# Expert layer: low halves of the normed inputs on GpSimd from a full copy by ScalarE, and each norm begun two inner tiles earlier

### What does this kernel compute?

```python
def _layernorm(x, axis=-1, eps=1e-05):
    m = jnp.mean(x, axis=axis, keepdims=True)
    v = jnp.var(x, axis=axis, keepdims=True)
    return (x - m) / jnp.sqrt(v + eps)
...
    def _L0_ffn_ref(x, gate_w, gate_b, rms_w, w1, b1, w2, b2):
        ...
        logits = xf @ gate_w.T + gate_b
        ...
        h = jax.nn.gelu(jnp.einsum('nd,edh->neh', xf, w1) + b1, approximate=False)
        y = jnp.einsum('neh,ehd->ned', h, w2) + b2
        out = (y * norm_g[:, None, None]).sum(axis=1)
        return out.reshape(B, S, D)
...
    x = x + 0.5 * _L0_ffn_ref(_layernorm(x, axis=-1), ...)
    x = x + _L0_attn_ref(_layernorm(x, axis=-1), ...)
    x = x + 0.5 * _L0_ffn_ref(_layernorm(x, axis=-1), ...)
    x = x + 0.5 * _L1_ffn_ref(_layernorm(x, axis=-1), ...)
    x = x + _L1_attn_ref(_layernorm(x, axis=-1), ...)
    x = x + 0.5 * _L1_ffn_ref(_layernorm(x, axis=-1), ...)
```

### What does the change do?

The low halves `y_lo` of the next stage and `z_lo` of the head attention are no longer computed by VectorE from PSUM. ScalarE writes a full float32 copy `turn_full` of the transposed tile after the high half (two more copies of 128x512 for each), and GpSimd subtracts the high half from it, right after its gelu low half of the same inner tile. `turn` is free once ScalarE's four copies are done. `turn_full` is shared by both uses, so each copy waits for the subtraction of the one before. The norm of a stage begins at inner tile 20 in place of 22; the transposes (`NEXT_AT`, five tiles later), the application and the copies move with it, and the tiles where the plan may put a head norm (`Z_HT`) and head projections (`QKV_HT`) end two tiles earlier. VectorE also waits until the norm before has been applied, before it writes the norm's columns again.

```diff
--- before.py
+++ after.py
@@ -365,6 +365,7 @@
         y_lo = sb("y_lo", [P, 2, KD, SEQ], F16)
         z_hi = sb("z_hi", [P, KD, SEQ], F16)
         z_lo = sb("z_lo", [P, KD, SEQ], F16)
+        turn_full = sb("turn_full", [P, KD, SEQ])
         g_full = sb("g_full", [P, GBUF, SEQ])
         g_hi = sb("g_hi", [P, GBUF, SEQ], F16)
         g_lo = sb("g_lo", [P, GBUF, SEQ], F16)
@@ -426,7 +427,7 @@
         GATE_AT = (5, 7)
         GAIN_AT = 9
         LN_PARTS = 2
-        PREP_AT = 22
+        PREP_AT = 20
         NEXT_AT = PREP_AT + 5
         LAG = AHEAD
 
@@ -473,6 +474,12 @@
         norm_at = sorted([(z_slot[b], 0, b) for b in range(BATCH)]
                          + [(n * HID_TILES + PREP_AT, 1, n) for n in range(STAGES - 1)])
 
+        FIRST_SPLIT, SPLIT_STEPS, COPY_STEPS = 2 * KD, 3 * KD, 2 * KD
+
+        def y_split_at(n):
+
+            return FIRST_SPLIT + SPLIT_STEPS * n
+
         def norm_of(kind, which):
 
             return 1 + [(c, w) for _, c, w in norm_at].index((kind, which))
@@ -483,7 +490,7 @@
 
             def up(ht):
                 if ht == 0:
-                    pe.wait_ge(y_split, 4 * (n + 1))
+                    pe.wait_ge(y_split, y_split_at(n))
                 if first and ht % (EXPERT_HID // P) == 0:
                     pe.wait_ge(chunk_tail, 2 * (ht // (EXPERT_HID // P) + 1))
                 if not (first and ht < 4):
@@ -534,10 +541,10 @@
                         pe.wait_ge(normed, TILES * (norm_of(0, b) + 1))
                         pe.wait_ge(*freed)
                         transpose_tiles(pe, y, turn, ident[:, :]).then_inc(z_turned, 1)
-                        freed = (z_split, 4 * (b + 1))
+                        freed = (z_split, SPLIT_STEPS * b + COPY_STEPS)
                     if slot in qkv_slot[b]:
                         t = qkv_slot[b].index(slot)
-                        pe.wait_ge(z_split, 4 * (b + 1))
+                        pe.wait_ge(z_split, SPLIT_STEPS * (b + 1))
                         pe.wait_ge(*freed)
                         for lo, hi, out in ((0, 2 * D, turn[:, 0, :]), (2 * D, QKV, turn[:, 1, 0:D])):
                             for k in range(KD):
@@ -550,7 +557,7 @@
                     pe.wait_ge(normed, TILES * (norm_of(1, n) + 1))
                     pe.wait_ge(*freed)
                     transpose_tiles(pe, y, turn, ident[:, :]).then_inc(y_turned, 1)
-                    freed = (y_split, 4 * (n + 2))
+                    freed = (y_split, y_split_at(n) + COPY_STEPS)
             return freed
 
         def tile_at(t):
@@ -735,6 +742,8 @@
             if part == 0:
                 layernorm_stats(dve, norm_step, x[:, batch, :, :], stats)
             else:
+                if q > 0:
+                    dve.wait_ge(normed, TILES * q)
                 layernorm_columns(dve, norm_step, at, stats, ln_col, var[:, :], rstd[:, :], newton[:, :])
                 dve.wait_ge(norm_step, LN_STEPS * (q + 1) - 1)
                 dve.scalar_tensor_tensor(shift[:, :], ln_col[:, 3, :], -1.0, rstd[:, :], ALU.mult,
@@ -748,14 +757,26 @@
 
         def pool_stage(pool, n):
 
-            first = n == 0
+            odd, first, last_stage = n % 2, n == 0, n == STAGES - 1
             for ht in range(HID_TILES):
                 g = ht % GBUF
+                due = n * HID_TILES + ht - LAG
                 pool.wait_ge(gelu_done, 2 * (n * HID_TILES + ht + 1))
                 if not (first and ht < GBUF):
                     pool.wait_ge(down_done, n * HID_TILES + ht - GBUF + 1)
                 pool.tensor_tensor(g_lo[:, g, :], g_full[:, g, :], g_hi[:, g, :],
                                    ALU.subtract).then_inc(tail_done, 1)
+                for b in range(BATCH):
+                    if due == z_slot[b] + 5:
+                        pool.wait_ge(z_split, SPLIT_STEPS * b + COPY_STEPS)
+                        for k in range(KD):
+                            pool.tensor_tensor(z_lo[:, k, :], turn_full[:, k, :], z_hi[:, k, :],
+                                               ALU.subtract).then_inc(z_split, 1)
+                if ht == NEXT_AT + LAG + 1 and not last_stage:
+                    pool.wait_ge(y_split, y_split_at(n) + COPY_STEPS)
+                    for k in range(KD):
+                        pool.tensor_tensor(y_lo[:, 1 - odd, k, :], turn_full[:, k, :], y_hi[:, 1 - odd, k, :],
+                                           ALU.subtract).then_inc(y_split, 1)
 
         def head_piece(dve, j, i):
 
@@ -813,11 +834,6 @@
                         dve.wait_ge(x_added, TILES * (FIRST_PASS[b] + 1))
                     if z_slot[b] <= slot < z_slot[b] + LN_PARTS:
                         normalise(dve, norm_of(0, b), b, slot - z_slot[b])
-                    if slot == z_slot[b] + 6:
-                        dve.wait_ge(z_split, 4 * b + KD)
-                        for k in range(KD):
-                            dve.tensor_tensor(z_lo[:, k, :], turn[:, k, :], z_hi[:, k, :],
-                                              ALU.subtract).then_inc(z_split, 1)
                     for i in range(PIECES):
                         if slot == piece_slot[b][i]:
                             head_piece(dve, b, i)
@@ -828,12 +844,6 @@
                         dve.wait_ge(head_step, HEAD_STEPS * (BATCH_OF[n + 1] + 1))
                 if not last_stage and PREP_AT <= ht < PREP_AT + LN_PARTS:
                     normalise(dve, norm_of(1, n), BATCH_OF[n + 1], ht - PREP_AT)
-                if not last_stage and ht == NEXT_AT + 2:
-
-                    for k in range(KD):
-                        dve.wait_ge(y_split, 4 * (n + 1) + KD)
-                        dve.tensor_tensor(y_lo[:, 1 - odd, k, :], turn[:, k, :], y_hi[:, 1 - odd, k, :],
-                                          ALU.subtract).then_inc(y_split, 1)
 
         def act_stage(act, n):
             odd, first, last_stage = n % 2, n == 0, n == STAGES - 1
@@ -861,8 +871,10 @@
                         apply_norm(act, norm_of(0, b), b)
                     if due == z_slot[b] + 5:
                         act.wait_ge(z_turned, b + 1)
-                        for k in range(KD):
-                            act.activation(z_hi[:, k, :], turn[:, k, :], ACT.Copy).then_inc(z_split, 1)
+                        act.wait_ge(y_split, y_split_at(z_slot[b] // HID_TILES))
+                        for out in (z_hi, turn_full):
+                            for k in range(KD):
+                                act.activation(out[:, k, :], turn[:, k, :], ACT.Copy).then_inc(z_split, 1)
                     for i in range(2):
                         if due == piece_slot[b][SHIFT_PIECE[i]] + 3:
                             act.wait_ge(head_step, HEAD_STEPS * b + tile_at(HALF * (i + 1) - 1) + 18)
@@ -872,8 +884,11 @@
                     apply_norm(act, norm_of(1, n), BATCH_OF[n + 1])
                 if ht == NEXT_AT + LAG + 1 and not last_stage:
                     act.wait_ge(y_turned, n + 2)
+                    act.wait_ge(z_split, SPLIT_STEPS * sum(z_slot[b] + 6 <= n * HID_TILES + NEXT_AT for b in range(BATCH)))
                     for k in range(KD):
                         act.activation(y_hi[:, 1 - odd, k, :], turn[:, k, :], ACT.Copy).then_inc(y_split, 1)
+                    for k in range(KD):
+                        act.activation(turn_full[:, k, :], turn[:, k, :], ACT.Copy).then_inc(y_split, 1)
 
         small = acc[:, 0, :]
 
@@ -920,7 +935,7 @@
                 pe.wait_ge(normed, TILES)
                 transpose_tiles(pe, y, turn, ident[:, :]).then_inc(y_turned, 1)
                 pe.wait_ge(small_out, SMALL_STEPS)
-                freed = (y_split, 4)
+                freed = (y_split, FIRST_SPLIT)
                 for n in range(STAGES):
                     if n == 1:
                         pe.wait_ge(chunk_tail, len(chunks))
```

### Where does the old version spend its time?

How to read it: one execution, slowest core, us unless ns; L and a number is a source line. 1 busy time by engine, 2 the same in 40 slices (tenths; PEclk the granted TensorE clock), 3 DMA queues, 4 the chain that set the end, 5 groups by cost and what they waited for, 6 DMA issues and landing times. The chain is left out here.

```text
span 2762.3 us, 39915 instructions
## 1 busy us (share of the span) xinstructions
PE 2449.3 (89%) x14385; PEld 1352.4 (49%) x14385; DVE 2003.9 (73%) x3672; ACT 1568.6 (57%) x2345; POOL 1028.0 (37%) x987
## 2 busy tenths in 40 slices
PE   7999999989989998998999868588998998999387
PEld 3444444444444444444444347355665665666266
DVE  4379688897988989598861476667777768767866
ACT  6656454555546455554555342178777778777321
POOL 4434344444434443443544450124344334333200
PEclk9999999999999999999999977799999999999677
DMA  5200000000000000000000020000000000000101
GB/s 177 66 1 1 1 1 1 1 1 1 1 1 1 1 1 1 1 1 1 1 1 1 1 66 1 6 13 16 13 13 14 12 13 14 12 13 8 50 16 61
DMA packets 39397, 41.40 MB, mean 15 GB/s; under 512 B 8452, under 2 KB 35636, under 8 KB 39204
## 3 DMA queue, kind: packets, MB, share of 16 engines
q1 hardware_dynamic: 38228, 36.28, 4.5%
q0 software_dynamic: 976, 2.56, 0.3%
HBM read 25.58 MB, written 4.19 MB: 11 GB/s over the span
## 5 line engine op out<-in xcount | busy, mean ns | idle before, releaser
L757 POOL TENSOR_TENSOR g_lo<-g_full,g_hi 128x512 f16<-128x512 f32 x512 | 668.6, 1309 | 902.1 <-ACT g_hi L849 900.4
L849 ACT ACTIVATE g_full<-hid,b_col 128x512 f32<-128x512 f32 x512 | 351.6, 687 | 561.8 <-PE hid L152 560.3
L150 PE MATMUL hid<-y_hi,w_hi 128*128 128x512 f16 x1024 | 396.5, 387 | 39.5 <-DVE y_lo L835 34.9
L151 PE MATMUL hid<-y_lo,w_hi 128*128 128x512 f16 x1024 | 395.7, 386 | 0.0
L152 PE MATMUL hid<-y_hi,w_lo 128*128 128x512 f16 x1024 | 395.0, 386 | 0.0
L150 PE MATMUL acc<-g_hi,w_hi 128*128 128x512 f16 x1024 | 389.5, 380 | 5.2 <-POOL g_lo L757 5.2
L151 PE MATMUL acc<-g_lo,w_hi 128*128 128x512 f16 x1024 | 389.4, 380 | 0.0
L152 PE MATMUL acc<-g_hi,w_lo 128*128 128x512 f16 x1024 | 389.2, 380 | 0.0
L849 ACT ACTIVATE g_hi<-hid,b_col 128x512 f16<-128x512 f32 x512 | 348.8, 681 | 0.0
L2228 DVE TENSOR_REDUCE mla_m_col<-mla_ps 128x1 f32<-128x512 f32 (+3 forms) x512 | 226.0, 483 | 103.0 <-PE mla_ps L2070 96.2
L2404 POOL TENSOR_TENSOR mla_q_lo<-mla_q_full,mla_q_hi 64x512 f16<-64x512 f32 x128 | 147.4, 1151 | 282.7 <-ACT mla_q_full L2380 277.6
(11 more groups left out here) (376 smaller groups left out, 4977.2 us busy)
## 6 DMA issues: line engine op xcount, KB each, us to landing
latent_stage<-in_L_ffn_w_dram SPq DMA_DIRECT2D x16, 512.0 KB, 4.7
mla_q_hi<-mla_q_hi SPq DMA_DIRECT2D x128, 64.0 KB, 1.9
x<-in_L_attn_x_dram SPq DMA_DIRECT2D x8, 512.0 KB, 8.5
routed_w<-in_L_ffn_w_dram SPq DMA_DIRECT2D x4, 1024.0 KB, 8.4
out_dram<-x SPq DMA_DIRECT2D x8, 512.0 KB, 3.4
mla_sums<-mla_sum_row SPq DMA_DIRECT2D x128, 2.0 KB
latent_stage<-in_L_attn_Wq_dram SPq DMA_DIRECT2D x1, 1024.0 KB, 7.1
latent_stage<-in_L_attn_Wout_dram SPq DMA_DIRECT2D x1, 1024.0 KB, 9.4
```

What stands on the lines that cost most here:

```text
L150: pe.matmul(out, w_hi, v_hi, start=first, stop=False)
L151: pe.matmul(out, w_hi, v_lo, start=False, stop=False)
L757: pool.tensor_tensor(g_lo[:, g, :], g_full[:, g, :], g_hi[:, g, :], ALU.subtract).then_inc(tail_done, 1)
L849: act.activation(out[:, g, :], hid[:, ht % 4, :], ACT.Gelu, bias=b1_col[:, ht:ht + 1], scale=1.0 / WS).then_inc(gelu_done, 1)
```

### How long did it take before?

| | before |
|---|---|
| time, median of 3 runs | 2762.76 us (2761.63 to 2763.59) |
| profiled execution, its own time | 2764.16 us |
| its span | 2762.3 us |
| mean granted TensorE clock | 0.946 |
| busy TensorE / VectorE / ScalarE / GpSimd | 89% / 73% / 57% / 37% of the span |
| expert layer, from the first projection to the last | about 20 to 1586 us |
| in 20 to 1580 us, busy TensorE / VectorE / ScalarE / GpSimd | 1481.5 / 1161.3 / 850.5 / 668.6 us |

### What did the forecast say?

TensorE was taken to bound the kernel in the expert layer (20 to 1586 us); about 62 us gained, less 12 us at GpSimd and 14 us at VectorE, gave -36 us: 2727 us, between 2704 and 2750.

### Did it help?

Faster: a run takes 2.2% less time than it did.

The changed kernel took 2702.4 us (median; 2699.51 to 2704.64) against 2763.18 us before: 60.8 us faster, ratio 0.9779 with a 95% interval of 0.9764 to 0.9794.

The account below looks back on a forecast made before the run.

Parts of the forecast that it names:

- The cause: Expert-layer stage changes: TensorE waits 34.9 us in 8 of 15 for VectorE's low half, queued behind head work.
- the price against the gain: Expert layer: 12 us for late gelu tails on GpSimd and 14 us of returning waits, set against about 62 us gained.
- GpSimd's late gelu tails: GpSimd's next gelu tail up to some 0.5 us late in 15 stages and 8 head norms: 12 us lost.
- waits that would come back at VectorE: Expert layer: part of the gain returns as TensorE's waits for normed rows, taken as 14 us.
- the sum: Expert layer: about 62 us gained, against 12 us at GpSimd and 14 us at VectorE, giving -36 us.
- VectorE's slack: VectorE's 85.2 us of waiting for projections in the kernel before, which a faster TensorE was to use up.
- The gross gain: Stage changes and head projections: 34.9 + 7.7 us of waits and 8 x 2.4 us of slow clock, about 62 us.
- 8 times 2.4 us of slow clock: After stage-change stalls TensorE's granted clock is 0.50, giving away about 2.4 us each, 8 times.
- The rival: Stage changes: earlier norm makes 15 stages wait 3 us more, lose 2.4 us of clock; 81 us, 2794 us; slower 0.07.

### Why was the prediction right in its cause and too small in its size?

**The cause, right.** The prediction said that TensorE waited at 8 of 15 stage changes for the low half of the next input, since VectorE had head attention ahead of it in its queue, and ran at half clock after each stall. That wait is the main cause of the gain of 60.8 us. Before, it was 34.9 us; after, it is gone, but for the first stage. In a kernel with the low halves on GpSimd at their old inner tile (2712.3 us), making TensorE wait again only for VectorE to reach the old place, by a copy of 0.14 us, gave 2750.66 us: 38.3 of the 51.4 us of gain went with the wait alone.

**The step that failed: the price against the gain.** The prediction took off 12 us for GpSimd's late gelu tails and 14 us for waits that would come back at VectorE. TensorE's wait for gelu tails rose from 5.2 to 7.3 us, by 2.1 us in seven short waits, where the sum had 0.5 us at each of 23 places: at one stage change (387 to 391 us) GpSimd had both low halves done 4.4 us before they were needed, and the tail that queued behind them was still in time. The waits that hang on VectorE (for normed rows, and for the transposed tile until VectorE has read the layer's output or the head's values out of it) were 20.3 + 0 + 3.5 = 23.8 us before and 19.8 + 2.2 + 2.6 = 24.6 us after, 0.8 us more and not 14. So 2.9 us stand where 26 were taken off.

**Why little came back at VectorE.** The prediction expected a faster TensorE to use up VectorE's slack. VectorE waited 85.2 us for head projections before and still 75.8 us after. With the earlier start alone, where VectorE keeps its subtractions and TensorE is already 46 us faster, the same three waits are 21.0 + 5.3 + 0.8 = 27.1 us, 3.3 us more than before: most of the 14 us had no ground in this kernel. The rest fits the work that VectorE loses and that the sum did not credit. With 46 subtractions, 37.2 us in all, put back on VectorE, that nobody waits for, the changed kernel took 2718.64 us, 16.2 us more, and VectorE's busy time in the layer rose by 31.3 us (1144.3 to 1175.6). The change itself lowers it by 18.6 us (1162.9 to 1144.3); at 16.2 / 31.3 that is worth an estimated 10 us.

**The gross gain, near in part by luck.** The prediction counted 62 us: 34.9 + 7.7 us of waits and 8 times 2.4 us of slow clock. Both waits went. The clock gave less: TensorE is busy 14.3 us less for the same matmuls, not 19. The 2.4 us were read at one stage change, where 3.72 us of idle time were followed by a granted clock of 0.50, and not every stall cost that: after an equal idle time at another one, TensorE's next 12 matmuls took 2.41 us at a granted clock of 1.00. Both first matmuls of the kernel before, with their durations and the idle time before them, and the window behind the second (us, busy PE, PEld, DVE, ACT, POOL with instructions, granted clock, DMA share, GB/s):

```profile
403.12 0.61 PE L150 MATMUL hid<-y_hi,w_hi 128*128 128x512 f16 x1 [3.72 <-DVE y_lo L835]
...
1202.59 0.39 PE L150 MATMUL hid<-y_hi,w_hi 128*128 128x512 f16 x1 [3.72 <-DVE y_lo L835]
```

```profile
1202.00:1205.00 3.00, 2.41 (x12) 1.12 (x13) 2.93 (x4) 0.90 (x2) 0.00 (x0) 1.00 0.00 0
```

With the wait alone put back TensorE was busy 17.4 us longer, 2.2 us for each of 8 stalls on average. What the clock gave less was made up by a wait that the sum left out: that for the head input's low half, from 6.0 to 0.8 us.

**What the prediction did not separate.** It put the gain on GpSimd and took the two earlier tiles as help. Either alone nearly removes the wait: GpSimd at the old tile leaves 7.3 us of it (2712.3 us), VectorE at the earlier tile 2.8 us (2717.3 us). The lateness was at most 6.4 us in a stage, and two tiles are worth some 5 us. So one constant, the inner tile where the norm begins, would have brought 46.4 of the 60.8 us. What the other engine adds to it is that last 2.8 us, the head projections that no longer wait (3.6 and 3.1 us in the kernel with the earlier start alone, 0.8 us after), 2.5 us of the waits that hang on VectorE (27.1 to 24.6), and TensorE's busy time, 1474.3 us there and 1469.2 after.

**The rival, wrong.** The strongest way to the other side was that a norm two tiles earlier finds VectorE farther behind, so that each of 15 stages waits 3 us more for its rows. With the earlier start alone the wait for normed rows was 21.0 us against 20.3, and all waits that hang on VectorE grew by the 3.3 us above. The head plan moves two tiles with the norm; that this is why VectorE is no later was not tried by itself.

### What carries over to other kernels?

When an engine works through a queue in order, look at what stands ahead of an operation whose result another engine needs, and at the room at its deadline: here a place some 5 us earlier, one constant, was worth nearly as much as another engine. Price a stall of TensorE with the slow clock behind it, some 2 us each here beside 3 to 6 us of idle time. And when an operation leaves a pressed engine, credit that engine with its time, and look at how much of its slack the others' faster pace can really use up, before charging it for that pace.

### What did the runs show of the hardware?

A VectorE subtraction with both inputs in SBUF was mostly stretched beside GpSimd, and one with an input in PSUM was not. In the kernel before (the head inputs' low halves), and in the changed kernel with 46 subtractions, both inputs in SBUF, put on VectorE in their place (2725.8 us; min/median/max ns):

```profile
L819 DVE TENSOR_TENSOR z_lo<-turn,z_hi x16: 675/681/691, 137.7 to 1259.5; 128x512 f16<-128x512 f32 x16
```

```profile
L853 DVE TENSOR_TENSOR idle_out<-qkv_bias x30: 664/1507/1645, 88.8 to 1425.0; 128x512 f16<-128x512 f32 x30
```

Both are 128x512; the first, with `turn` in PSUM, never took more than 691 ns, the second up to 1645 ns. In the kernel before, the first of two subtractions with an input in PSUM lies wholly inside one of GpSimd's, and the two take 1.28 us together, as they do alone:

```profile
879.94 1.16 POOL L757 TENSOR_TENSOR g_lo<-g_full,g_hi 128x512 f16<-128x512 f32 x1 [2.03 <-ACT g_hi L849]
880.16 1.28 DVE L819 TENSOR_TENSOR z_lo<-turn,z_hi 128x512 f16<-128x512 f32 x2
```

In the kernel with the 46 subtractions put on VectorE:

```profile
88.58 1.34 POOL L768 TENSOR_TENSOR g_lo<-g_full,g_hi 128x512 f16<-128x512 f32 x1 [1.89 <-ACT g_hi L866]
88.84 2.24 DVE L853 TENSOR_TENSOR idle_out<-qkv_bias 128x512 f16<-128x512 f32 x2
90.72 1.37 POOL L768 TENSOR_TENSOR g_lo<-g_full,g_hi 128x512 f16<-128x512 f32 x1 [0.79 <-ACT g_hi L866]
```

The first subtraction (1.64 us of the 2.24) starts inside GpSimd's and outlasts it by some 0.6 us; the second starts while GpSimd is idle and takes 0.68 us, although GpSimd's next one begins before its end. Of the 46 subtractions, the 9 that met no work of GpSimd took 677 to 687 ns; of the 37 that did, 30 took 1505 to 1645 ns and 7 took 664 to 685. The Trainium skill, page "SBUF — State Buffer", section "Who interferes with whom", states that a VectorE instruction with two SBUF inputs contends with a GpSimd instruction that reads SBUF, and that one with at most one SBUF input, outside certain fast modes, does not. The traces agree with both in the main; the 7 show that an overlap does not always stretch the subtraction. It may also bear on the change itself: VectorE lost 29.4 us of subtractions, and its busy time fell by only 18.6 us. With 61.7 us of new work on GpSimd beside it (38.4 for the stages, 23.3 for the head inputs), its head products took longer on average, 1391 ns in place of 1354 for the scores and 1417 in place of 1385 for the values. That contention is the reason for the longer products was not tried by itself.
